# The last linear pass of a graph network kernel: one-hot expansion in source order and a scatter of runs, in place of a gather by edge

## The chip, the cores and the metric

One core of a Trainium2 chip runs one program. The metric is the device time in microseconds of that core. Before the change it is 5107.23 us (median of 3 runs, 5086.6 to 5107.46).

## The reference, cut to what matters

A graph has 3125 nodes with 128 float32 features, and 50000 edges (src, dst), sorted by dst. Four graph layers follow one another, each with `x = layernorm(x + layer(x))`. The change is in the last one:

```python
def _L3_gnn_ref(x, edge_index, W, b):
    src, dst = edge_index
    agg = jax.ops.segment_sum(x[src], dst, num_segments=3125)
    return relu((x + agg) @ W.T + b)
```

So each edge takes the 512-byte row of its source node and adds it to the row of its destination node.

## The kernel before

The nodes are cut into 25 blocks of 128 (node = 128 x block + local number). A sorting stage at the start places the edges into 432 chunks of 128 slots. All edges of a chunk have their destination in one block. Inside a destination block the edges are ordered by the block of their source, and those with one pair of blocks fill runs of 4 consecutive slots (`RUN = 4`). Empty slots are blank: their local numbers are -1, so their column or row of a one-hot matrix is zero. For each slot the kernel keeps `dloc` (local destination), `sloc` (local source) and `srcidx` (source row), and for each chunk `blkrow` (its destination block).

A second order, by source, exists for the backward half of the message layers: 126 groups (`NG`, 18 iterations of 7) of 128 lanes. A lane is a run, and all runs of a group have their sources in one block (`group_row`). `run_idx` gives the run of each lane. A backward stage gathers 128 runs of 4 rows, 2 KB each, builds four 128x128 one-hot matrices and accumulates four float32 products.

Work goes in this order: sort, pass A (linear, with counts), dense stages, pass B, dense stages, two message layers (each a loop over the chunks and then the backward stage `runs_by_source` on GpSimd/POOL, L730, with TensorE/PE at L1779), dense stages with the store of `table_y` (L582), pass C, two layer norms, pass D, the last dense stage and layer norm.

A linear pass (`linear`) has 27 iterations of 16 chunks. POOL gathers 128 rows of 512 bytes for each chunk by an indirect DMA (L681), at most 16 ahead. VectorE/DVE builds the chunk's one-hot matrix from `dloc` (L1196, two chunks to a semaphore step). PE multiplies it with the gathered rows into PSUM (L1724), and DVE adds the product to `acc` (L1184). Ahead of pass D, SP stores the nodes to `table_x3` in 4 DMAs (L586), POOL waits for them, and DVE clears `acc` (L1175); behind it one DVE instruction adds `acc` to the nodes (L1458).

Each float32 product of 128x128 by 128x128 has two matmul records in the profile, so 864 records are the 432 chunks of a pass.

The initial DMAs of SP are, in order: keys, weights, bias rows, the blank rows of `hb_dram` (L502), blank records (L503, 5350 KB), the first edge features (L507); then 25 blanks of last chunks (L520). POOL follows with 25 scatters of blanks (L666), and then with the scatters of the records (L675).

Of the kernel before, what the change touches and what calls it, by code (L numbers as in the profile page):

```python
# [16 lines left out]
P = 128  # L17
# [26 lines left out]
assert NG <= P  # L44
CELLS = 32
# [47 lines left out]
def gnn_kernel(nc, src, dst, etype, x, ea, wpack, rows, out):  # L93
    ctx = ExitStack()
    with ctx:
# [3 lines left out]
        def sem(name):  # L99
            return ctx.enter_context(nc.semaphore(name))  # L100
# [7 lines left out]
        x3_dram = nc.dram_tensor("table_x3", (NPAD, D), F32).ap()  # L108
# [4 lines left out]
        hb_runs = hb_dram.rearrange("(n k) r -> n (k r)", k=RUN)  # L113

# [25 lines left out]
        run_idx = sb("run_of_lane", [P, NG], I32)  # L140
        last_run = sb("last_runs", [CELLS, NB], I32)
# [42 lines left out]
        lane_no = take(1)  # L184
        key_i = take(2 * EC).bitcast(I32).rearrange("p (k e) -> p k e", k=2)
# [78 lines left out]
        ot_bf = ot_sb.rearrange("p n f -> p (n f)").bitcast(BF16)[:, 0:4 * 2 * P].rearrange("p (n f) -> p n f", n=4)  # L264
        c6 = take(2 * TYPES).rearrange("p (k t) -> p k t", k=2)
# [8 lines left out]
        back_ps = psum[:, 0:NB * P]  # L274
# [58 lines left out]
        class Stage:  # L333
            def __init__(self, groups, taker):
# [8 lines left out]
            ("xT", GROUPS, "act"), ("aggT", GROUPS, "act"), ("h1", GROUPS, "act"),  # L343
# [7 lines left out]
            ("x2T", GROUPS, "act"), ("y", 2 * NB, "act"), ("r2", GROUPS, "act"), ("hT", GROUPS, "act"),  # L351
# [3 lines left out]
                 ["aggT", "agg2T", "x1T", "accT0", "accT1", "x2T", "hT"]}  # L355
# [43 lines left out]
        Y0 = [16 * SORT_ITERS] * SORT_GROUPS + [16]  # L399
# [37 lines left out]
        pass_d = Linear("d", 5, x3_dram, srcidx, stored=6 * STORED)  # L437
        acc_clear = {p: sem(f"clear{k}") for k, p in enumerate([pass_a, pass_b, *layers, pass_c, pass_d])}
# [41 lines left out]
        for p in [pass_a, pass_b, pass_c, pass_d]:  # L480
            counters += [p.added, p.mm]
        counters += [pass_b.turned_out, pass_b.c6]
# [8 lines left out]
        def _(sp):  # L491
# [10 lines left out]
            sp.dma_start(hb_dram[NS:NS + RUN, :], hb_blank[0:RUN, :]).then_inc(hb_blank_out, 16)  # L502
            sp.dma_start(rec_chunks[:, FULL:NCH, :], rec_blank.unsqueeze(1).to_broadcast([P, NCH - FULL, REC]))\  # L503
# [39 lines left out]

            for g0, g1 in TABLE_PARTS:
# [38 lines left out]
            for g0, g1 in TABLE_PARTS:  # L583
                b = slice(4 * g0, min(4 * g1, NB))
                sp.wait_ge(ready["hT"], g1)
                sp.dma_start(x3_dram.rearrange("(b p) f -> p b f", p=P)[:, b, :], nA[:, b, :]).then_inc(tables, 16)  # L586
# [10 lines left out]
        def _(pool):  # L597
# [33 lines left out]
            for j in range(4):  # L631
# [20 lines left out]
                      allow_small_or_imprecise_dtypes=True).then_inc(cell_consts, 1)  # L652
            pool.iota(run_no, [[1, P]], base=0, channel_multiplier=P,
# [66 lines left out]
            def runs_by_source(L):  # L720
                pool.wait_ge(groups_ready, 1)
                pool.wait_ge(hb_blank_out, 16)
# [14 lines left out]
            for L in layers:  # L737
                message(L)
                runs_by_source(L)
            for h in range(8):  # L740
                pool.wait_ge(y_out[h], Y0[h] + 16 * len(range(h, NB, 8)))
            linear(pass_c)
            linear(pass_d)
# [3 lines left out]
        def _(act):  # L747
# [65 lines left out]
            act.wait_ge(cell_consts, 12)  # L813
# [53 lines left out]
            evacuate("xT", nB)  # L867
            evacuate("aggT", nC)
# [67 lines left out]
            evacuate("r2", nC)  # L936
            norm(2)
            norm(3)
            evacuate("hT", nB)
# [5 lines left out]
        def _(dve):  # L945
# [12 lines left out]
            dve.wait_ge(cell_consts, 12)  # L958
# [183 lines left out]
            link(dve.tensor_scalar(run_idx[:, :], banks[4][:, 0:NG], float(BLANK_RUN), None, ALU.add))  # L1142
# [763 lines left out]
```

## Time and profile before

| | us |
|---|---|
| median of 3 runs | 5107.23 |
| range of the 3 runs | 5086.6 to 5107.46 |
| the profiled execution, its own time | 5126.93 |
| its span, first to last instruction | 5125.2 |
| mean granted clock of PE | 0.691 of full speed |

The rows below are from the profiled execution. PE is TensorE's matmul, PEld its weight load, DVE VectorE, ACT ScalarE, POOL GpSimd, SP SyncE; a q behind a name is that engine's own queue of instructions. A group is all instructions of one line, operation and shape: how many, how long in total, mean ns of one, then the idle time of the engine just ahead of them and what ended it. `PEclk` is the granted share of PE's full clock: 0.50 is 1.2 GHz and 1.00 is 2.4 GHz; a value between is a mean over a stretch with both. `DMA` is the mean busy share of the 16 DMA engines.

### The profile page before, as it was taken

The page shows a single profiled execution, that of the slowest core. Times are in us where ns is not written, and L with a number is a line of the kernel's source. Part 1 is how long each engine was busy: PE and PEld are TensorE (multiplying, and loading weights), DVE is VectorE, ACT ScalarE, POOL GpSimd, SP SyncE. Part 2 cuts the span into 40 slices and gives each one's busy share as a digit, 9 for nine tenths or more (in the row PEclk, how much of TensorE's full clock was granted, in tenths as well). Part 3 has the DMA queues.
Part 4 walks back from the last instruction along what each step waited for, and adds up shares of the span by engine and source line. Part 5 has one row for each costly group of instructions (what it writes and reads, how often), then busy time and mean ns, then how long its engine had stood idle before and what let it go on. Part 6 is the DMA issues. An engine that isn't in the chain of part 4 may idle for free.

```text
span 5125.2 us, 85285 instructions
## 1 busy us (share of the span) xinstructions
PE 3589.5 (70%) x18258; PEld 2826.5 (55%) x18259; DVE 2678.8 (52%) x8970; ACT 1089.9 (21%) x2631; POOL 3187.7 (62%) x3298
## 2 busy tenths in 40 slices
PE   6976657888899997677776767776787444344444
PEld 4765546777778886455456645554765333233333
DVE  6333345666435554777774477776442444544433
ACT  2321110000011113333336623332751000100001
POOL 1067777777357774577765467775624777467772
PEclk9998885555555555788888978887986555555555
DMA  3033332222311113677786567778633112321113
GB/s 114 8 119 132 130 114 68 52 53 53 34 40 52 53 52 29 174 182 183 188 165 170 142 172 183 183 185 153 188 77 108 52 53 52 33 59 52 52 52 31
DMA packets 471922, 511.52 MB, mean 100 GB/s; under 512 B 117733, under 2 KB 383134, under 8 KB 471727
## 3 DMA queue, kind: packets, MB, share of 16 engines
q0 software_dynamic: 138144, 348.28, 27.9%
q1 hardware_dynamic: 333712, 162.40, 13.3%
q8 instruction: 36, 0.59, 0.0%
q14 instruction: 30, 0.25, 0.0%
HBM read 368.30 MB, written 142.14 MB: 100 GB/s over the span
## 4 chain that ended last, share of the span: by engine, by line
PE 32%; POOL 19%; issue 18%; DMA 13%; DVE 11%; DVEq 4%; ACT 2%; POOLq 1%; ACTq 0%; SPq 0%
PE psum L1724 11%; POOL arena L681 10%; POOL records L675 7%; DMA arena<-table_x,gather_index_ring 3%; DMA arena<-table_uw,gather_index_ring 3%; PE psum L1716 3%; DVE arena L1184 3%; DMA arena<-table_y,gather_index_ring 3%; DVEq L1187 2%; DMA arena<-backward_messages,run_of_lane 2%; PE psum L1720 2%; PE psum L1680 2%; PE psum L1678 2%; PE psum L1698 2%; POOL arena L730 2%
## 5 line engine op out<-in xcount | busy, mean ns | idle before, releaser
L1724 PE MATMUL psum<-arena 128*128 128x128 f32 x3456 | 1184.3, 472 | 629.1 <-DMA arena<-table_x,gather_index_ring 322.8
L1184 DVE TENSOR_TENSOR arena<-arena,psum 128x128 f32 (+1 forms) x2844 | 816.2, 287 | 1049.4 <-PE psum L1724 724.8
L1724 PEld LDWEIGHTS psum<-arena 128*128 128x128 f32 x3456 | 872.0, 328 | 744.8 <-DVE arena L1184 539.8
L681 POOL DMA_INDIRECT arena<-table_uw,gather_index_ring x864 | 876.1, 1014 | 508.4 <-issue 233.0
L681 POOL DMA_INDIRECT arena<-table_y,gather_index_ring x432 | 408.7, 946 | 262.9 <-DMA table_y<-arena 114.7
L681 POOL DMA_INDIRECT arena<-table_h,gather_index_ring x432 | 407.9, 944 | 239.6 <-issue 115.8
L675 POOL DMA_INDIRECT records<-arena,sort_index_ring x392 | 380.9, 972 | 258.9 <-DVE arena L1084 140.3
L681 POOL DMA_INDIRECT arena<-table_x,gather_index_ring x432 | 409.8, 949 | 195.9 <-issue 105.1
L681 POOL DMA_INDIRECT arena<-x_in_rows,gather_index_ring x432 | 425.8, 986 | 140.7 <-issue 117.3
L1754 PE MATMUL psum<-arena 128*128 128x128 f32 x1728 | 340.9, 325 | 186.2 <-ACT arena L910 174.7
L1744 PE MATMUL psum<-arena 128*128 x2592 | 464.0, 322 | 0.0
L1754 PEld LDWEIGHTS psum<-arena 128*128 128x128 f32 x1728 | 254.1, 212 | 280.9 <-DVE arena L1184 237.5
L1196 DVE TENSOR_SCALAR arena<-iota,dst_local 128x128 f32<-128x128 f32 x1304 | 324.7, 302 | 118.4 <-issue 118.3
L1736 PE MATMUL psum<-ident,arena 128*128 128x128 f32 x868 | 220.6, 343 | 213.0 <-issue 110.2
L1744 PEld LDWEIGHTS psum<-arena 128*128 128x128 bf16 x2592 | 290.2, 112 | 109.1 <-issue 3.1
L902 ACT ACTIVATE arena<-psum 128x256 bf16<-128x256 f32 x434 | 166.3, 383 | 810.3 <-PE psum L1736 806.6
L754 ACT ACTIVATE arena<-psum 128x512 f32<-128x512 f32 (+1 forms) x91 | 47.8, 556 | 1359.5 <-PE psum L1663 1225.1
L1779 PE MATMUL psum<-arena 128*128 128x128 f32 x2016 | 284.4, 294 | 73.5 <-ACT arena L775 47.4
L730 POOL DMA_INDIRECT arena<-backward_messages,run_of_lane x252 | 248.3, 985 | 139.7 <-issue 64.5
L1267 DVE TENSOR_TENSOR arena<-arena 128x512 f32<-128x512 f32 x432 | 297.1, 688 | 46.8 <-DMA arena<-table_uw,gather_index_ring 32.1
L1280 DVE TENSOR_TENSOR arena<-arena,psum 128x512 f32<-128x512 f32 x432 | 294.5, 682 | 32.0 <-PE psum L1744 30.7
L1779 PEld LDWEIGHTS psum<-arena 128*128 128x128 f32 x2016 | 253.0, 199 | 105.0 <-ACT arena L775 74.0
(270 smaller groups left out, 5312.8 us busy)
## 6 DMA issues: line engine op xcount, KB each, us to landing
backward_messages<-arena SPq DMA_DIRECT2D x108, 516.0 KB
arena<-records SPq DMA_DIRECT2D x108, 512.0 KB, 4.4
arena<-table_uw,gather_index_ring POOLq DMA_INDIRECT x864, 3.1
arena<-ea_in_rows SPq DMA_DIRECT2D x98, 128.0 KB, 2.4
table_y<-arena SPq DMA_DIRECT2D x25, 384.0 KB, 2.3
arena<-x_in_rows,gather_index_ring POOLq DMA_INDIRECT x432, 2.6
arena<-table_h,gather_index_ring POOLq DMA_INDIRECT x432, 2.5
arena<-table_y,gather_index_ring POOLq DMA_INDIRECT x432, 2.5
```

The source lines that it names most:

```text
L675: pool.indirect_dma_start(out=rec_dram, out_offset=bass.IndirectOffsetOnAxis(ap=srow[:, e:e + 1], axis=0), in_=staging[:, e, :], in_offset ...
L681: pool.indirect_dma_start(out=gat_sb[:, n, k, 0:wide], out_offset=None, in_=rows, in_offset=bass.IndirectOffsetOnAxis(ap=gring[:, 2 * n + ...
L730: pool.indirect_dma_start(out=hb_in[:, g % BACK_GROUPS, :], out_offset=None, in_=hb_runs, in_offset=bass.IndirectOffsetOnAxis(ap=run_idx[: ...
L1184: dve.tensor_tensor(slot, slot, ps, ALU.add).then_inc(p_added, 1)
L1196: last = dve.tensor_scalar(onehot[:, n % 4, k, :], iota128[:, :], dloc[:, bass.ds(col, 1)], cw[:, bass.ds(col, 1)] if p.weighted else None ...
L1267: dve.tensor_tensor(pre[:, n % 2, :, :].rearrange("p k (d f) -> p k d f", d=2), gat_sb[:, n, :, :].rearrange("p k (d f) -> p k d f", d=2), ...
L1280: dve.tensor_tensor(pre[:, n % 2, :, :], pre[:, n % 2, :, :], pre_ps[n % 4][:, :].rearrange("p (k f) -> p k f", k=2), ALU.add).then_inc(L. ...
L1724: last = pe.matmul(sum_ps[n % 2][:, k * 256:k * 256 + D], onehot[:, n % 4, k, :], gat_sb[:, n, k, 0:D], start=True, stop=True)
L1736: last = pe.transpose(tr_ps[n % 2][:, k * P:(k + 1) * P], onehot[:, n % 4, k, :], ident[:, :])
L1744: last = pe.matmul(pre_ps[n % 4][:, k * 2 * D:(k + 1) * 2 * D], ot_bf[:, n % 4, k * P:(k + 1) * P], piece[:, bass.ds(blks[2 * n + k], 1), ...
L1754: last = pe.matmul(sum_ps[n % 2][:, k * D:(k + 1) * D], onehot[:, n % 4, k, :], hid[:, n, k, 0:D], start=True, stop=True)
L1779: last = pe.matmul(banks[g][:, 0:D], back_hot[:, (2 * g + e // 2) % 7, e % 2, :], hb_rows[:, g, e, 0:D], start=e == 0, stop=e == RUN - 1)
```

## The change

Pass D no longer gathers. It is made in two parts. Part one goes through the 126 groups in source order. For a group, SP loads the local source numbers of its 512 edges (2 KB) once to each of the 128 partitions; DVE compares them with the partition's number, which gives the one-hot matrices of 4 x 128 edges; PE multiplies each with the group's block of nodes; ACT copies the 128x512 result out of PSUM; POOL scatters it as 128 runs of 2 KB to `source_rows` in DRAM, which is in chunk order. Part two goes through the 432 chunks: SP loads 8 chunks at a time (512 KB, six slots), DVE makes the one-hots from `dloc`, and PE accumulates all products in PSUM, which holds the 25 blocks. PE reads block numbers into registers for each 7 groups and each 8 chunks. Seven DVE adds then take the sums out.

The local source numbers are prepared earlier: four transposes of `sloc` behind pass A (stage "list"), a store to DRAM, 126 small indirect gathers by POOL between the last backward stage and pass C, four transposes behind the stage "r2" (stage "lanes") and a store. A DMA at the start fills all of `source_rows` with blanks (432 x 128 rows of 512 bytes, 28.3 MB), second in SP's order behind `hb_dram`'s. The store of `table_x3` is gone.

```diff
@@ SP
             sp.dma_start(hb_dram[NS:NS + RUN, :], hb_blank[0:RUN, :]).then_inc(hb_blank_out, 16)
+            sp.dma_start(xs_chunks, hb_blank[:, 0:D].unsqueeze(1).to_broadcast([P, NCH, D])).then_inc(hb_blank_out, 16)
...
-                sp.dma_start(x3_dram.rearrange("(b p) f -> p b f", p=P)[:, b, :], nA[:, b, :]).then_inc(tables, 16)
...
+            def load_lanes(p, i, g):
+                sp.dma_start(lane_in[:, g, :], lanes_of_group[bass.ds(i * BACK_GROUPS + g, 1), :].to_broadcast([P, RUN * P]))\
+                    .then_inc(p.lanes_in[g], 16)
+            def load_rows(p, s, chunk):
+                sp.dma_start(rows_in[:, s * SLOT:(s + 1) * SLOT, :], xs_chunks[:, bass.ds(chunk, SLOT), :])\
+                    .then_inc(p.rows_in[s], 16)
...
+                sp.wait_ge(p.src_hot, START + NG)
+                for g in range(BACK_GROUPS):
+                    sp.wait_ge(p.sent[g], p.sent0 + 16 * BACK_ITERS)
+                for s in range(SLOTS):
+                    load_rows(p, s, s * SLOT)
+                with sp.Fori(0, WIDE_ITERS - 1) as j:
+                    for s in range(SLOTS):
+                        sp.wait_ge(p.mm, START + j * WIDE_PAIRS + (SLOT // 2) * (s + 1))
+                        load_rows(p, s, (j + 1) * WIDE + s * SLOT)
@@ POOL
+            pool.wait_ge(meta_in, LISTED)
+            for g in range(NG):
+                pool.indirect_dma_start(
+                    out=src_lanes[:, g * RUN:(g + 1) * RUN], out_offset=None, in_=list_dram,
+                    in_offset=bass.IndirectOffsetOnAxis(ap=run_idx[:, g:g + 1], axis=0)).then_inc(lanes_in_order, 16)
             for h in range(8):
                 pool.wait_ge(y_out[h], Y1[h])
             linear(pass_c)
-            linear(pass_d)
+                for g in range(NG):
+                    n, i = g % BACK_GROUPS, g // BACK_GROUPS
+                    pool.wait_ge(p.rows_out, START + g + 1)
+                    pool.indirect_dma_start(
+                        out=xs_dram, out_offset=bass.IndirectOffsetOnAxis(ap=run_to[:, g:g + 1], axis=0),
+                        in_=src_rows_sb[:, n, :], in_offset=None).then_inc(p.sent[n], 16)
@@ ACT
+                        act.wait_ge(p.rows_mm, START + i * BACK_GROUPS + (g + 1))
+                        act.wait_ge(p.sent[g], i * 16 + p.sent0)
+                        act.activation(src_rows_sb[:, g, :], banks[g], ACT.Copy).then_inc(p.rows_out, 1)
@@ DVE
-            linear(pass_d)
-            dve.tensor_tensor(nC, acc[:, :, 0:D], nA, ALU.add).then_inc(ready["hT"], 1)
+                        dve.wait_ge(p.lanes_in[g], i * 16 + (p.lanes_in0[g] + 16))
+                        dve.wait_ge(p.rows_mm, START + i * BACK_GROUPS + (g - 6))
+                        dve.tensor_scalar(src_hot[:, g, :], lane_in[:, g, :], lane_col[:, 0:1], None, ALU.is_equal)\
+                            .then_inc(p.src_hot, 1)
+                dve.memset(total_ps, 0.0).then_inc(acc_clear, 1)
+                    for n in range(WIDE_PAIRS):
+                        dve.wait_ge(p.mm, START + i * WIDE_PAIRS + (n - 3))
+                        for k in range(2):
+                            last = dve.tensor_scalar(onehot[:, n % 4, k, :], iota128[:, :],
+                                                     dloc[:, bass.ds(i * WIDE + (2 * n + k), 1)], None, ALU.is_equal)
@@ PE
+            pe.wait_ge(lanes_in_order, 16 * NG)
+            groups("lanes", emit_lanes)
             linear(pass_c)
-            linear(pass_d)
+                        for e in range(RUN):
+                            last = pe.matmul(banks[g][:, e * D:(e + 1) * D], src_hot[:, g, e * P:(e + 1) * P],
+                                             p.nodes[:, bass.ds(blks[g], 1), :].rearrange("p a f -> p (a f)"),
+                                             start=True, stop=True)
+                        pe.wait_ge(p.rows_in[s], i * 16 + (p.rows_in0[s] + 16))
+                                last = pe.matmul(at.rearrange("p a f -> p (a f)"), onehot[:, n % 4, k, :],
+                                                 rows_in[:, s * SLOT + c + k, :], start=False, stop=False,
+                                                 skip_group_check=True)
```

## Rows read from the trace of the kernel before

**Rows 1.** the page: span, and POOL and granted clock in 40 slices of 128 us

```profile
span 5125.2 us, 85285 instructions
...
POOL 1067777777357774577765467775624777467772
PEclk9998885555555555788888978887986555555555
```

**Rows 2.** busy time by stretch: us, PE, PEld, DVE, ACT, POOL, PEclk, DMA share, GB/s

```profile
4499.00:5058.00 559.00, 258.84 (x864) 200.71 (x864) 220.28 (x922) 0.00 (x0) 409.77 (x432) 0.50 0.24 51
...
2740.00:2860.00 120.00, 99.96 (x738) 88.51 (x736) 57.49 (x185) 97.54 (x279) 90.97 (x93) 1.00 0.72 203
...
2300.00:2600.00 300.00, 219.11 (x1266) 152.64 (x1265) 230.38 (x686) 97.03 (x212) 213.78 (x210) 0.85 0.76 184
```

**Rows 3.** groups by shape between 4500 and 5125 us

```profile
L681 POOL DMA_INDIRECT arena<-table_x,gather_index_ring x432 | 409.8, 949 | 195.9 <-issue 105.1 <-DMA table_x<-arena 64.5 <-DVE gather_index_ring L1179 14.9
L1724 PE MATMUL psum<-arena 128*128 128x128 f32 x864 | 258.8, 455 | 346.5 <-DMA arena<-table_x,gather_index_ring 322.8 <-DVE arena L1184 22.0 <-DVE arena L1196 1.7
...
L1196 DVE TENSOR_SCALAR arena<-iota,dst_local 128x128 f32<-128x128 f32 x432 | 104.8, 286 | 39.5 <-issue 39.5
...
L754 ACT ACTIVATE arena<-psum 128x512 f32<-128x512 f32 x12 | 7.1, 598 | 602.5 <-PE psum L1663 571.8 <-PE psum L1680 30.7
```

**Rows 4.** timeline at both ends of pass D: start us, us

```profile
4488.91 6.50 DVE L1364 TENSOR_SCALAR arena<-arena,small 128x128 f32<-128x128 f32 x25
...
4499.43 0.95 POOL L681 DMA_INDIRECT arena<-table_x,gather_index_ring  x1 [64.54 <-DMA table_x<-arena]
...
5039.59 0.94 POOL L681 DMA_INDIRECT arena<-table_x,gather_index_ring  x1 [0.30 <-issue]
...
5054.84 3.49 DVE L1458 TENSOR_TENSOR arena<-arena 128x3200 f32<-128x3200 f32 x1
```

**Rows 5.** timeline of POOL between 3762 and 3916 us

```profile
3762.27 1.01 POOL L730 DMA_INDIRECT arena<-backward_messages,run_of_lane  x1 [0.30 <-issue]
3877.96 0.95 POOL L681 DMA_INDIRECT arena<-table_y,gather_index_ring  x1 [114.68 <-DMA table_y<-arena]
...
3914.81 0.94 POOL L681 DMA_INDIRECT arena<-table_y,gather_index_ring  x1 [17.18 <-PE psum L1724]
```

**Rows 6.** groups by shape, backward stage of layer 0 (2720 to 2900 us)

```profile
L1779 PE MATMUL psum<-arena 128*128 128x128 f32 x1008 | 141.1, 292 | 38.1 <-ACT arena L775 23.8 <-DVE arena L1318 13.0
```

**Rows 7.** waits, of the first 60 us and of the whole span: us, times, longest

```profile
PE psum L1474 <- DMA bias_spread<-rows_in: 13.7, 1, 13.7
...
PE psum L1736 <- issue: 110.2, 52, 2.6
```

**Rows 8.** busy time by stretch, columns as in the second group

```profile
1700.00:1750.00 50.00, 47.65 (x207) 42.90 (x206) 27.19 (x126) 7.69 (x20) 37.81 (x41) 0.50 0.19 52
3850.00:3860.00 10.00, 10.00 (x32) 5.91 (x32) 0.00 (x0) 6.99 (x16) 0.00 (x0) 1.00 0.75 299
```

**Rows 9.** DMA issues: KB each, median us from issue to landing

```profile
arena<-records SPq DMA_DIRECT2D x108, 512.0 KB, 4.4
...
records<-arena SPq DMA_DIRECT2D x1, 5350.5 KB, 27.3
arena<-backward_messages,run_of_lane POOLq DMA_INDIRECT x252, 3.8
...
table_h<-arena SPq DMA_DIRECT2D x3, 512.0 KB, 3.2
```

**Rows 10.** instructions that write or read `records`: ns min/median/max, first and last start

```profile
L675 POOL DMA_INDIRECT records<-arena,sort_index_ring x392: 956/960/3227, 276.7 to 775.8; - x196
...
L520 SPq DMA_DIRECT2D records<-arena x25: 340/340/352, 70.9 to 104.3; - x25
L666 POOL DMA_INDIRECT records<-arena,last_runs x25: 909/913/1110, 106.6 to 136.0; - x25
L503 SPq DMA_DIRECT2D records<-arena x1: 402/402/402, 6.8 to 6.8; - x1
```

More of the change, by code:

```diff
@@ L44 @@
 assert NG <= P
+SLOT = 8
+SLOTS = 6
+WIDE = SLOT * SLOTS
+WIDE_ITERS = NCH // WIDE
+WIDE_PAIRS = WIDE // 2
+LIST_PARTS = 4
+LIST = NCH // LIST_PARTS
+assert NCH % WIDE == 0 and LIST_PARTS * LIST == NCH and LIST <= P
 CELLS = 32
@@ L542, in _ @@
             load_fields(NCH, NCH - BODY)
+            sp.wait_ge(S["list"].out, S["list"].end)
+            sp.dma_start(list_dram[0:BLANK_RUN, :].rearrange("(n c l) k -> c n (l k)", n=LIST_PARTS, l=RUNS),
+                         list_rows[0:LIST, :, :]).then_inc(meta_in, 16)
+            sp.dma_start(list_dram[BLANK_RUN:BLANK_RUN + 1, :], src_lanes[0:1, 0:RUN]).then_inc(meta_in, 16)
             for g0, g1 in TABLE_PARTS:
@@ L867, in _ @@
             evacuate("xT", nB)
+            st = S["list"]
+            for k in range(LIST_PARTS):
+                act.wait_ge(st.mm, st.mm0 + k + 1)
+                act.activation(list_rows[0:LIST, k, :], banks[k][0:LIST, 0:P], ACT.Copy).then_inc(st.out, 1)
             evacuate("aggT", nC)
@@ L936, in _, with expanded @@
             evacuate("r2", nC)
+            st = S["lanes"]
+            for e in range(RUN):
+                act.wait_ge(st.mm, st.mm0 + e + 1)
+                act.activation(lane_rows[0:NG, e, :], banks[e][0:NG, 0:P], ACT.Copy).then_inc(st.out, 1)
             norm(2)
             norm(3)
+            def expanded(p):
+                with act.Fori(0, BACK_ITERS) as i:
+                    for g in range(BACK_GROUPS):
+                        act.wait_ge(p.rows_mm, START + i * BACK_GROUPS + (g + 1))
+                        act.wait_ge(p.sent[g], i * 16 + p.sent0)
+                        act.activation(src_rows_sb[:, g, :], banks[g], ACT.Copy).then_inc(p.rows_out, 1)
+            expanded(pass_d)
             evacuate("hT", nB)
@@ L1394, in _ @@
             linear(pass_a)
+            dve.memset(src_lanes[0:1, 0:RUN], -1.0).then_inc(ready["list"], 1)
             link(dve.tensor_copy(outdeg[:, :], count_ps[:, 0:NB]))
@@ L1786, in _, with emit_list @@
             linear(pass_a)
+            def emit_list(g, bank):
+                return pe.transpose(bank[0:LIST, 0:P], sloc[:, g * LIST:(g + 1) * LIST], ident[:, :])
+            pe.wait_ge(ready["list"], 1)
+            groups("list", emit_list)
             turn("aggT", acc, ready["aggT"])
@@ L1845, in _, with emit_lanes @@
             node_rows("r2", [(nB, wrs[:, :])], l2_row[0:1, :])
-            linear(pass_c)
-            linear(pass_d)
-            pe.wait_ge(ready["hT"], GROUPS + 1)
+            def emit_lanes(e, bank):
+                return pe.transpose(bank[0:NG, 0:P], src_lanes.rearrange("p (g e) -> p e g", e=RUN)[:, e, :],
+                                    ident[:, :])
+            pe.wait_ge(lanes_in_order, 16 * NG)
+            groups("lanes", emit_lanes)
+            pe.wait_ge(S["lanes"].out, S["lanes"].end)
```

127 lines of the change are left out of this document (108 added, 19 removed).

## The prediction

> **What bounds the kernel now.** I read the page first. Its span is the total to which every saving is applied, and its slices show that the last fifth of the span looks alike: POOL seven tenths busy or more, PE's clock at its lower level [rows 1]. The busy times by stretch say the same of pass D: in 559 us POOL is busy 410 us, PE 259 at 1.2 GHz, DVE 220, and the DMA engines are used to 0.24 [rows 2]. The groups by shape then give the unit. A gather keeps POOL busy for 949 ns and the next one follows 0.30 us later, "issue", so the step is 1.25 us, and 432 x 1.25 = 540 us [rows 3, 5]. The idle time of PE ends with the arrival of a gather (323 of 347 us) [rows 3]: PE waits for POOL, not for DVE. The timeline at the edges dates the pass. The nodes are ready when the last normalization ends at 4488.91 + 6.50 = 4495.4, the first gather starts at 4499.4, and the sum is there at 5054.84 + 3.49 = 5058.3 [rows 4]. So 562.9 us can be attacked; 540 of them are POOL's issue of gathers. Pass C has the same step and stays.
>
> **What is removed.** All 432 gathers, the 432 additions on DVE, the store of the table (4 us between 4495.4 and 4499.4), the clear of `acc`, hidden behind that store, and the one addition of 3.5 us. In total 562.9 us, against which part one, part two and three edges are set.
>
> **Part one, 126 groups.** A group costs each engine the following.
> - POOL: one scatter instead of 3.4 gathers. With the gathers' step, 1.25 us; the scatters of the records take 960 ns, alike [rows 5, 10].
> - PE: four products. At 1.2 GHz a product takes 258.8 / 432 = 0.60 us [rows 3], so 2.40 for the group; at 2.4 GHz the backward stage shows 141.1 / 504 = 0.28 [rows 6], so 1.12.
> - ACT: one copy of 128x512, 0.60 us [rows 3]. DVE: a comparison of 512 columns; at the 3.49 us for 3200 columns it is 0.56 [rows 4], at four times L1196's 286 ns 1.14 [rows 3]. Both lie below the others.
> - DMA: 256 KB in and 256 KB out, 524 KB. The backward stage moves rows of 2064 bytes at 203 GB/s with a share of 0.72, thus 282 GB/s when full [rows 2]; the store of `table_y`, rows of 3072 bytes, 299 at 0.75, thus 399 [rows 8]. All at 282 gives 1.86 us a group, all at 399 gives 1.31, and loads at the one and scatters at the other 0.93 + 0.66 = 1.59.
>
> Seven buffers let these overlap, so the slowest one sets the step: DMA at 1.59 to 1.86 if PE has its full clock, PE at 2.40 if not. The clock is the choice to be made. The backward stage, with the same four products every 1.27 us, has 1.00 throughout; the message loop, PE busy 219 of 300 us, has 0.85, so it falls back at times [rows 2]. Here PE at full clock would be busy 1.12 of 1.7 us, 0.66, a little less than in the message loop. I take the full clock for two thirds of the groups: 2/3 x 1.63 + 1/3 x 2.40 = 1.88 us, 237 us for the part. The bounds are 1.31 (165 us) and 2.40 (302 us).
>
> The Trainium skill (DMA: Bandwidth & Descriptors, Where 436 GB/s comes from) sets about 358 GB/s as the limit between HBM and SBUF; by that price a group is an estimated 1.46 us and the part 185 us. No row here reaches it with 2 KB rows.
>
> **Part two, 432 chunks in 54 slots of 8.** PE: 8 products, 2.27 us at 2.4 GHz and 4.80 at 1.2. Each slot begins with 8 reads of block numbers into registers. The message loop shows what they cost: PE stands still on "issue" for 110.2 / 52 = 2.1 us where it reads 16 [rows 7], so I add 1.06 for 8. At the lower clock the queue ahead of PE can hide them. That gives 3.30 and 4.80 us. DVE needs 8 x 0.29 = 2.3 us [rows 3], and the DMA 524 KB at 282 GB/s, 1.86 us: both below PE. The sums stay in PSUM, so nothing waits for an addition. With PE busy 2.27 of 3.30 us at full clock, 0.69, I take the same mixture: 2/3 x 3.30 + 1/3 x 4.80 = 3.80 us, 205 us. The bounds are 2.29 (124 us, reads hidden, DVE's pace) and 5.86 (316 us, cold and nothing hidden).
>
> **Edges.** Fill of part one: the lane loads wait for all nodes; landing about 3 us, comparison 0.6, products 2.4, copy 0.6, together 7 us. Turn: SP waits for every scatter before it loads a row, so 0.95 to issue, 3.8 to land, 4.4 for the first 512 KB [rows 9], 9 us; the clearing of PSUM lies under it. End: seven adds for one, 5 us. Sum of the new pass: 7 + 237 + 9 + 205 + 5 = 463 us, 100 less than 562.9.
>
> **What the preparation costs.** The 126 small gathers are queued on POOL between the last backward gather (3762.27) and pass C, and PE waits for them too. POOL was idle there until 3877.96, 114.7 us [rows 5]. 126 x 1.25 = 157.5, so pass C's first gather starts at 3763.6 + 157.5 = 3921.1. This isn't a delay of 43 us: before, POOL sent 16 gathers and then waited until 3914.81 for PE, which was still in "r2" [rows 5]. Now PE is through with "r2" and "lanes" when the first rows arrive, the 17th gather starts at 3921.1 + 20 = 3941.1, and pass C, bound by POOL, shifts by 26 us. Stage "list" adds 0 to 3 us behind pass A (four copies of ACT under 0.60 each, partly under DVE's work); I take 2. "lanes" lies in POOL's shadow and costs nothing; without that, 3 us. The two constants more on POOL at the start are below 1 us.
>
> The blanks, 28.3 MB, are 54 times 512 KB, and a store of that size and layout lands in 3.2 us [rows 9], so at most 173 us. Queued behind them are the blank records, the first edge features and SP's wait ahead of its 25 blanks. The blank records landed 27.3 us after 6.8 [rows 9, 10]; with the blanks 207. Then 34 us for SP's 25 (70.9 to 104.3) and 34 for POOL's 25 with landing: 275, and the first record is scattered at 276.7 [rows 10]. At 282 GB/s it is 202. I take 0; the cover is the sorting on PE and DVE, and each us beyond 276.7 would count in full.
>
> **Sum.** -100 + 26 + 2 = -72 us. The profiled execution took 5126.9, about 20 more than the median of the runs: 5055 in its terms, and 5107.2 - 72 = 5035 for the median.
>
> **Rivals.**
> - **Full clock throughout.** The backward stage keeps 1.00 with the same products [rows 2]. Part one 126 x 1.59 = 200, part two 54 x 3.30 = 178, edges 21: 399, so -164 + 28 = -136, 4971. Chance 0.21. With part one at 1.31 and part two at DVE's pace it would be 165 + 124 + 21 = 310, -225, 4882: 0.03.
> - **Lower clock in one part.** Part one 302 and the rest as forecast: 528, net -7. Part two 259: 517, net -18. About 5095, no change to be told. 0.11.
> - **Lower clock throughout.** Pass B keeps PE busy 47.7 of 50 us and has 0.50 all the same [rows 8]. Then 302 + 259 + 21 = 582, +19 + 28 = +47, 5154. Chance 0.12; against it stands that the backward stage, with nothing but such products, has the full clock. The Trainium skill (TensorE: Matmul & The Clock Gate, HAM oscillation) has the clock drop each time a DMA wait outlasts a tile's products; by that rule part one would end here. The 0.85 of the message loop bears it out in part.
> - **One row read 128 times.** Every lane load takes all its bytes from one 2 KB place in DRAM. The only such loads before are the four of `bias_spread`, 64 KB each: PE waited for them until 13.7 us [rows 7]. SP issues them from 3 us on, behind 2.1 MB of weights, which need about 7 us at 300 GB/s; so 256 KB took up to 3.6 us beyond. At 3.6 us a group part one is 454 us, the pass 680, net +145: 5252, slower. It decides from a group step of (562.9 - 28 - 21 - 205) / 126 = 2.45 us. For it: nothing else measures it. Against it: those loads may have landed well before 13.7, behind the weights' last bytes. Chance 0.10.
>
> **Chances and range.** Forecast 0.43, its own range 4990 to 5080. A change under 0.5%, some 25 us, can't be told from none here. Faster: 0.43 + 0.21 + 0.03 = 0.67, and 0.01 of the one-part case. Same 0.11, slower 0.21. The range 4925 to 5165 takes in the full clock and the lower clock; it leaves out the row read 128 times and what lies beyond the bounds, under 2 in 10.
>
> **What would show it.** In the profile after: 126 scatters at a step near 1.9 us, with the copies of ACT, and DMA near full; then PE busy with stops of 1 us each 8 chunks; PEclk between 0.7 and 0.9 in both. The first gather of pass C near 3921, its 17th near 3941. The first record scatter still near 277. The prediction is wrong if a lane load takes longer than 2.4 us when they follow one another, if PE stays at 0.50, if POOL's scatters of 2 KB take well over 1 us, or if the sort starts late.

## The result, and the profile after

The changed kernel takes 4884.64 us, the median of 4 runs (4867.97 to 4889.95); the kernel before took 5107.34 beside it (4 runs, 5086.6 to 5110.46). The ratio is 0.9574, with an interval from 0.9549 to 0.9599: 222.7 us less. The forecast was 5035, in a range from 4925 to 5165. The direction was right, the size was three times too small, and the time lies below the range, close to the 4882 that had been written down with a chance of 0.03.

The profiled execution took 4882.18 us, so it may be set against the 5126.9 of before. First the page: the span, POOL, the granted clock and the rate in 40 slices of 122 us; [rows 1] answer to them.

```profile
span 4880.4 us, 87232 instructions
...
POOL 0157777777717777277777546777657777773720
PEclk9999895555555555688888898888889655555997
...
GB/s 296 64 105 133 130 124 80 52 53 53 50 28 50 52 53 52 53 171 187 189 186 169 169 132 179 188 190 189 174 164 140 83 53 52 52 53 36 400 277 98
```

The slices that held pass D had POOL at seven tenths and the clock at 0.5. Slices 38 and 39 are the new pass: the rate is 400 and 277 GB/s, the clock's digit is 9, and POOL has nothing to do after the first part. In the first slices the blanks show as 296 GB/s. The two parts by stretch come next (us, PE, PEld, DVE, ACT, POOL busy, granted clock, DMA share, GB/s); the first row of [rows 2] is what they replace.

```profile
4516.10:4682.40 166.30, 130.05 (x991) 124.25 (x989) 64.12 (x130) 74.56 (x125) 125.07 (x125) 0.92 0.99 381
4689.80:4812.00 122.20, 111.50 (x864) 101.88 (x864) 96.78 (x424) 0.00 (x0) 0.00 (x0) 0.99 0.81 225
```

Part one has a step of 166.3 / 125 = 1.33 us a group instead of 1.88, part two 122.2 / 54 = 2.26 us a slot instead of 3.80. The groups by shape, from 4505 to 4810 us, say what each engine did (busy us, mean ns of one, idle before and its releasers), and the waits from 4508 to 4690 who waited for whom (us in total, times, longest).

```profile
L2006 PE MATMUL psum<-arena 128*128 x1008 | 133.7, 296 | 82.2 <-DVE arena L1579 69.9 <-ACT arena L1048 9.2 <-issue 2.4
L834 POOL DMA_INDIRECT source_rows<-arena,run_written_by_lane x126 | 126.2, 1001 | 109.6 <-ACT arena L1048 77.0 <-issue 32.6
L2022 PE MATMUL psum<-arena 128*128 128x128 f32 x848 | 109.7, 283 | 23.3 <-DMA arena<-source_rows 12.7 <-DVE arena L1587 6.9 <-issue 0.2
L1587 DVE TENSOR_SCALAR arena<-iota,dst_local 128x128 f32<-128x128 f32 x429 | 97.7, 284 | 31.3 <-PE psum L2022 31.2
L1048 ACT ACTIVATE arena<-psum 128x512 f32<-128x512 f32 x126 | 75.3, 598 | 101.2 <-DMA source_rows<-arena,run_written_by_lane 65.0 <-PE psum L2006 36.2
L1579 DVE TENSOR_SCALAR arena<-arena,lane_number 128x512 f32<-128x512 f32 x126 | 63.1, 501 | 101.1 <-DMA arena<-src_local_by_group 93.7 <-PE psum L2006 7.0
```

```profile
DVE arena L1579 <- DMA arena<-src_local_by_group: 93.7, 114, 3.6
...
POOL source_rows L834 <- ACT arena L1048: 77.0, 20, 68.4
...
ACT arena L1048 <- DMA source_rows<-arena,run_written_by_lane: 65.0, 95, 2.0
...
POOL source_rows L834 <- issue: 32.6, 106, 0.6
```

In part one DVE waits for lane loads 114 times and ACT for scatters 95 times: both ends of the chain wait for transfers. But POOL is close behind. Of its 77.0 us, 68.4 are the one wait ahead of the first scatter; in the part itself it waits 8.6, and 125.1 busy + 32.6 issue + 8.6 = 166.3. So DMA and POOL's issue are within 6% of each other as the bound. In part two PE's only long wait, 12.7 us, is the turn.

PE has a cost in part one too: once for each 7 groups it reads 7 block numbers into registers, and the instruction is slow there (ns min/median/max).

```profile
L1999 PEldq TENSOR_LOAD <-block_of_group x18: 1070/2434/3536, 4508.3 to 4665.3; - x18
```

In this execution PE's queue covers nearly all of it: PE stands on "issue" for 2.4 us in part one.

**Where the 244.8 us of the spans went.** The nodes are ready at 4508.1 (4495.4 before), the first scatter starts at 4516.1, the last at 4682.4, part two's products run from 4689.8 to 4812.2, and the sums are there after the seven adds:

```profile
4810.18 1.86 PEld L2022 LDWEIGHTS psum<-arena 128*128 128x128 f32 x16 [0.27 <-issue]
4812.27 3.88 DVE L1594 TENSOR_TENSOR arena<-psum,arena 128x512 f32<-128x512 f32 x7 [1.53 <-PE psum L2022]
```

The pass thus takes 308.1 us instead of 562.9, -254.8. From the last backward gather to the nodes it is 32.6 longer, and what follows the pass 2.7 shorter. The remaining -19.9 lie ahead of the last backward gather (3742.4 instead of 3762.3), in code that hardly changed; the kernel before varies by 24 us between its own runs, and the execution that was profiled was a long one. The two traces part in the two message layers, whose code is the same: their first gather starts at 2074.7 and 2075.4, their last at 3568.9 and 3548.8. Against the medians, 222.7 us are the change.

The preparation, by the instructions' rows (ns min/median/max, first and last start):

```profile
L822 POOL DMA_INDIRECT arena<-src_local_by_run,run_of_lane x126: 940/944/3627, 3743.6 to 3905.6; - x126
```

```profile
L755 POOL DMA_INDIRECT records<-arena,sort_index_ring x392: 956/960/4239, 276.4 to 776.4; - x196
...
L564 SPq DMA_DIRECT2D records<-arena x25: 340/340/353, 128.6 to 162.0; - x25
L746 POOL DMA_INDIRECT records<-arena,last_runs x25: 909/913/1089, 165.6 to 195.0; - x25
L547 SPq DMA_DIRECT2D records<-arena x1: 98452/98452/98452, 6.5 to 6.5; - x1
```

[Rows 10] answer to the second fence. The first record is scattered at 276.4 instead of 276.7: the blanks cost nothing, although SP's 25 small stores start 58 us later and POOL's 25 scatters 59.

### The profile page after: what moved, and what is told of

The parts are those of the page before. It is cut to its first block, busy times and chain, and to the rows that moved or that the text cites. A ratio compares the mean times of both kernels' runs of the same rounds, so it can differ in the third digit from the quotient of the medians.

```text
span 4880.4 us, 87232 instructions
## 1 busy us (share of the span) xinstructions
PE 3554.8 (73%) x19274; PEld 2837.3 (58%) x19275; DVE 2621.6 (54%) x8615; ACT 1167.5 (24%) x2765; POOL 3029.4 (62%) x3120
## 4 chain that ended last, share of the span: by engine, by line
PE 32%; issue 17%; POOL 17%; DVE 14%; DMA 12%; DVEq 5%; ACT 2%; POOLq 0%; ACTq 0%; SPq 0%
PE psum L1861 10%; POOL records L755 7%; POOL arena L761 5%; DMA arena<-table_y,gather_index_ring 4%; DVE arena L1300 3%; PE psum L1853 3%; DMA arena<-src_local_by_group 3%; POOL arena L822 2%; DVEq L1303 2%; PE psum L1857 2%; DVE arena L1396 2%; DVE arena L1383 2%; DMA arena<-backward_messages,run_of_lane 2%; PE psum L2022 2%; PE psum L1835 2%
## 5 line engine op out<-in xcount | busy, mean ns | idle before, releaser
L1861 PE MATMUL psum<-arena 128*128 128x128 f32 x2592 | 925.6, 478 | 292.9 <-DMA arena<-table_y,gather_index_ring 274.7
L1300 DVE TENSOR_TENSOR arena<-arena,psum 128x128 f32 (+1 forms) x2412 | 691.6, 287 | 779.2 <-PE psum L1861 487.0
L1861 PEld LDWEIGHTS psum<-arena 128*128 128x128 f32 x2592 | 671.0, 329 | 351.2 <-DVE arena L1300 271.2
L1891 PE MATMUL psum<-arena 128*128 128x128 f32 x1728 | 332.1, 319 | 176.4 <-ACT arena L1009 159.0
L1891 PEld LDWEIGHTS psum<-arena 128*128 128x128 f32 x1728 | 247.1, 206 | 270.7 <-DVE arena L1300 234.6
L1001 ACT ACTIVATE arena<-psum 128x256 bf16<-128x256 f32 x434 | 166.3, 383 | 803.7 <-PE psum L1873 795.2
L1916 PE MATMUL psum<-arena 128*128 128x128 f32 x2016 | 281.4, 290 | 76.1 <-ACT arena L870 49.0
L1643 PE MATMUL psum<-arena 128*128 128x256 f32 x784 | 213.6, 419 | 136.0 <-DVE arena L1196 97.2
L1916 PEld LDWEIGHTS psum<-arena 128*128 128x128 f32 x2016 | 247.9, 195 | 109.6 <-ACT arena L870 77.9
L1009 ACT ACTIVATE arena<-arena 128x512 f32<-128x512 f32 x432 | 269.4, 624 | 86.6 <-DVE arena L1396 86.5
L1873 PEld LDWEIGHTS psum<-ident,arena 128*128 128x128 f32 x868 | 111.8, 163 | 286.3 <-issue 161.1
```

What stands on the lines that cost most here:

```text
L1009: act.activation(hid[:, n, :, 0:2 * D], pre[:, n % 2, :, :], ACT.Relu).then_inc(L.relu, 1)
L1300: dve.tensor_tensor(slot, slot, ps, ALU.add).then_inc(p_added, 1)
L1861: last = pe.matmul(sum_ps[n % 2][:, k * 256:k * 256 + D], onehot[:, n % 4, k, :], gat_sb[:, n, k, 0:D], start=True, stop=True)
L1873: last = pe.transpose(tr_ps[n % 2][:, k * P:(k + 1) * P], onehot[:, n % 4, k, :], ident[:, :])
L1891: last = pe.matmul(sum_ps[n % 2][:, k * D:(k + 1) * D], onehot[:, n % 4, k, :], hid[:, n, k, 0:D], start=True, stop=True)
L1916: last = pe.matmul(banks[g][:, 0:D], back_hot[:, (2 * g + e // 2) % 7, e % 2, :], hb_rows[:, g, e, 0:D], start=e == 0, stop=e == RUN - 1)
```

## The experiments

A repeat of the changed kernel on another chip comes first, since single executions are compared below.

> The changed kernel as it is, on the same chip as the next runs. Ratio to the kernel before near 0.957. Part one took 166, 168 and 176 us in three profiles of unchanged code for it; 165 to 177 here, part two 122 to 123.

It took 4889.17 us (4 runs), the kernel before 5110.55, ratio 0.9578 (0.9549 to 0.9607). Part one took 167.8 us and part two 122.9: the two parts repeat within 1.5 us.

**Part one: bytes, rows or POOL?** The lane load fetches its 2 KB twice, 512 KB a group, into a buffer of its own.

```diff
-sp.dma_start(lane_in[:, g, :], lanes_of_group[bass.ds(i * BACK_GROUPS + g, 1), :].to_broadcast([P, RUN * P]))
+sp.dma_start(lane_two[:, g, :, :], lanes_of_group[bass.ds(i * BACK_GROUPS + g, 1), :].unsqueeze(1).to_broadcast([P, 2, RUN * P]))
```

> Every lane load of part one brings its 2 KB row twice to each partition (512 KB instead of 256; only the first copy is used). In the changed kernel a group takes 1.33 us from scatter to scatter. Theory 'bytes' (the DMA engines are full at some 400 GB/s and set the step): 786 KB a group, 1.97 us, so part one takes 80 us more, 246 instead of 166. Rival 'issue' (POOL's step of 1.27 us sets it, DMA full by coincidence): at 400 GB/s the same 1.97 us would have to show, so it predicts a rise only beyond 1.33 x 400 / real limit; if the limit of the engines were the skill's 435 GB/s or more, 1.8 us or less, +60 us. The prediction's own theory on the clock (full clock only for two thirds of the time at a PE load of 0.7) expects PEclk well under 0.8 here, as PE is busy less than half; if the clock stays over 0.8, that theory falls.

It took 4984.47 us (2 runs), 0.9724 of the 5126.03 of before beside it. The stretch of part one, columns as above:

```profile
4537.50:4780.40 242.90, 171.04 (x1000) 151.59 (x1000) 63.00 (x125) 74.84 (x125) 122.28 (x125) 0.84 1.02 397
```

The step went from 1.33 to 1.94 us: 256 KB more cost 0.61 us, 430 GB/s at the margin. The transfers set the step, not POOL. The edit doubles the packets of a load with its bytes, so it can't tell the two apart; the experiment with bf16 below, with fewer bytes in the same packets, can. PE had as many products in a part 1.5 times as long, and its granted clock was still 0.84.

Next, the 128 partitions take 128 different 2 KB rows of `table_uw` in place of one.

```diff
-sp.dma_start(lane_in[:, g, :], lanes_of_group[bass.ds(i * BACK_GROUPS + g, 1), :].to_broadcast([P, RUN * P]))
+sp.dma_start(lane_in[:, g, :], uw_dram[0].rearrange("(n k) f -> n (k f)", k=2)[g * P:(g + 1) * P, :])
```

> The lane loads read 128 different rows of 2 KB (of the table of message layer 0) instead of one row 128 times; so the one-hots of part one are wrong and its products are of other values, the work is the same. If reading one place 128 times is neither dear nor cheap, the step stays at 1.33 us (part one 166 us, +-5). If a repeated row were cheap and the 400 GB/s were owed to it, the step rises to 1.6 to 1.86 us, part one +34 to +66 us. If it were dear, the step falls to POOL's 1.27.

4929.49 us (one run); part one took 23.5 us longer than in the changed kernel, more than an equal price allows and less than the 34 to 66 of a dear one:

```profile
4536.60:4726.40 189.80, 135.11 (x993) 131.76 (x991) 67.18 (x131) 74.75 (x125) 124.64 (x126) 0.86 0.91 336
```

The waits of part one (4538 to 4726) and PE's reads of block numbers say why:

```profile
DVE arena L1579 <- PE psum L2006: 104.3, 108, 7.2
...
PE psum L2006 <- issue: 43.5, 16, 5.6
...
DVE arena L1579 <- DMA arena<-table_uw: 6.3, 9, 1.1
```

```profile
L1999 PEldq TENSOR_LOAD <-block_of_group x18: 1072/3346/6905, 4529.6 to 4708.2; - x18
```

DVE hardly waits for the lane loads any more (6.3 us for 88.5 in the changed kernel) but for PE, and PE stands on "issue" 16 times, 43.5 us in all, each time between one set of 7 groups and the next, where it reads block numbers. So PE set this step, and 336 GB/s is what was asked for, not what such rows can give. One row read 128 times isn't dear by this, as it moved at 381 GB/s; whether different rows are dearer was asked once more, with 128 rows of 2064 bytes of `backward_messages`, the rows of the stage from which the rate of 282 GB/s had come. They lie one behind the other there, while that stage gathers scattered ones. In both experiments the same seven sets of 128 rows come round in each iteration.

```diff
+sp.dma_start(lane_in[:, g, :], hb_runs[g * P:(g + 1) * P, :])
```

> As e2, but each partition's lane load is a row of 2064 bytes of the backward messages (its first 2048 are used), so the rows are those from which the prediction took 282 GB/s. The products are of other values. e2's rows of 2048 bytes gave a step of 1.52 us. If rows of 2064 bytes really move at 282 GB/s, the load takes 0.94 us and with the scatter's 0.66 the step is 1.6 to 1.9. If the 282 was no limit, but a rate asked for by POOL's gathers divided by a share that doesn't measure how full the engines are, the step stays at 1.52, +-0.05.

4888.93 us, with the kernel before at 5102.53:

```profile
4518.90:4687.30 168.40, 127.14 (x993) 122.34 (x992) 65.96 (x130) 74.73 (x125) 127.36 (x126) 0.92 0.98 379
```

The step is 1.35 us, for 1.33 in the changed kernel and 1.34 in its repeat, at 379 GB/s, and DVE waits for these loads again (58.2 us). It is below the 1.52 that was expected, because 1.52 came from the run in which PE set the step. Rows of 2064 bytes, all different, move as fast as one repeated, so 282 GB/s was no limit for loads of such rows.

**Part two: the register reads.** The products take fixed blocks, and no number is read.

```diff
-blks = nc.values_load_multi_w_load_instructions(blkrow[0:1, bass.ds(i * WIDE + s * SLOT, SLOT)], ...)[1]
+blks = [(s * SLOT + c) % NB for c in range(SLOT)]
```

> PE reads no block numbers in part two: the chunks go to fixed blocks (so the sums land in wrong blocks; same number of products). The prediction's price, 1.06 us for 8 reads: part two falls from 122 us by 54 x 1.06 = 57. The rival, reads hidden behind the products that PE has queued: it falls by 54 x 0.2 = 11 us or less.

4883.48 us (one run). Part two went from 122.4 to 98.4:

```profile
4712.20:4810.60 98.40, 98.40 (x863) 98.40 (x864) 93.13 (x424) 0.00 (x0) 0.00 (x0) 0.98 1.16 280
```

PE is busy for all of it and waits for nothing, so a product back to back costs 98.4 / 432 = 0.228 us, and eight reads cost 24.0 / 54 = 0.44 us on the path. The reads themselves, in the changed kernel (ns min/median/max):

```profile
L1823 PEldq TENSOR_LOAD <-block_of_chunk x81: 1102/2192/2370, 1456.9 to 3536.8; - x81
L2013 PEldq TENSOR_LOAD <-block_of_chunk x54: 588/592/617, 4681.5 to 4809.3; - x54
```

One instruction reads all eight, 0.59 us. The first row mixes two prices for the same 16 numbers. In the kernel before, pass B comes first and the message loop of layer 0 second:

```profile
L1686 PEldq TENSOR_LOAD <-block_of_chunk x27: 1102/1106/1296, 1457.3 to 1977.1; - x27
L1686 PEldq TENSOR_LOAD <-block_of_chunk x27: 1105/2272/2554, 2078.7 to 2680.2; - x27
```

A read of 16 lasts 1.11 us in the one and 2.27 in the other, so the price depends on the stage; why isn't known. On the same chip the unchanged code (next run) took 4912.58, 29.1 us more than this one, of which 24.1 lie in part two and 8.0 in part one: the 24 us reach the end, as near as two single executions tell.

The counterpart, reading them twice, told nothing:

```diff
+blks = nc.values_load_multi_w_load_instructions(blkrow[0:1, bass.ds(i * WIDE + s * SLOT, SLOT)], ...)[1]
```

> PE reads the 8 block numbers of each slot twice in part two, the first result unused. The prediction's price: +57 us. The rival (hidden while PE's queue holds products): the second 8 reads find less cover, so between 0 and 57 us; under 20 us says that the cover is about as long as both.

The compiled program has 87232 instructions, as the changed kernel: the second reads fell away, and this is a third execution of the changed kernel. It took 4912.58 us, with part one at 176.1 (362 GB/s) and part two at 122.5. PE stands on "issue" for 15.1 us in this part one, for 2.4 in the first profile. So part one varies by some 10 us with nothing changed, with PE's reads of block numbers, and part two by less than 1.

Sixteen numbers in one read, for two slots, on top of the version with bf16 below:

```diff
+if s % 2 == 0:
+    both = nc.values_load_multi_w_load_instructions(blkrow[0:1, bass.ds(i * WIDE + s * SLOT, 2 * SLOT)], ...)[1]
+blks = both[(s % 2) * SLOT:(s % 2 + 1) * SLOT]
```

> e9 with the block numbers of part two read 16 at a time for two slots. A read instruction for 8 takes 0.59 us and one for 16 takes 1.10 in the traces. If the instruction's own time counts, less 0.15 us hidden, two slots lose 0.95 instead of 0.88: part two stays at 122 us, +-3. If each read has a fixed stop (as the prediction's 1.06 us for 8 from a stop of 2.1 us for 16 would not have it either), part two falls by about 54 x 0.2 = 11 us.

4850.4 us (4 runs), ratio 0.9506 (0.949 to 0.9522).

```profile
L2021 PEldq TENSOR_LOAD <-block_of_chunk x27: 1102/1109/1132, 4643.3 to 4774.0; - x27
```

27 x 1.109 = 29.9 us against 54 x 0.592 = 32.0: in this part the read costs mostly by the number, 0.065 us each. Part two took 124.9 us against 122.0 without it, no gain, as expected.

**The clock.** Each one-hot of part two is made a second time, into scratch, so that DVE sets the pace and PE waits for it.

```diff
+dve.tensor_scalar(ot_sb[:, n % 4, k * P:(k + 1) * P], iota128[:, :],
+                  dloc[:, bass.ds(i * WIDE + (2 * n + k), 1)], None, ALU.is_equal)
```

> In part two DVE makes each one-hot twice (the first into a scratch tile), so a slot of 8 chunks costs DVE 16 x 0.24 = 3.9 us instead of 1.9 and DVE becomes the bound: part two 54 x 3.9 = 211 us instead of 122. PE is then busy 1.9 of 3.9 us, under half. The prediction held that the clock falls for a third of the time at a load of 0.7; by it PEclk is 0.8 or less here, and part two is still DVE's 211 us, as even the lower clock's 4.8 us would only be reached in part. If the clock stays at 1.00, then a load of half in products alone holds it, and the prediction's mixture had no ground.

4914.77 us (one run); part two:

```profile
4673.60:4842.10 168.50, 137.34 (x864) 110.75 (x864) 166.55 (x848) 0.00 (x0) 0.00 (x0) 0.98 0.58 163
```

DVE was full, 3.12 us a slot, and the granted clock stayed at 0.98 with the same products spread over 168 us. The part was expected at 211 us: a one-hot lasts 0.285 us as in [rows 3], but back to back they overlap and one follows each 166.55 / 848 = 0.196 us.

**The blanks.** A second set of 28 MB is stored to a tensor of its own, behind the first.

```diff
+sp.dma_start(more_blanks.rearrange("(c p) f -> p c f", p=P), hb_blank[:, 0:D].unsqueeze(1).to_broadcast([P, NCH, D])).then_inc(hb_blank_out, 16)
```

> A second 28.3 MB of blanks is written at the start, to another tensor, behind the first. In the changed kernel SP could issue its 25 small blanks at 128.6 us; the second lot adds about 100 us (28.3 MB at 280 GB/s). Then POOL's 25 start near 265 and end near 298, and the first record is scattered at about 298 instead of 276.4: +21 us in the whole, if the cover is as the prediction has it. If the whole +100 us show, there was no cover; if nothing shows, the engines are faster than 280 GB/s for it or the wait isn't what holds the scatters.

```profile
L757 POOL DMA_INDIRECT records<-arena,sort_index_ring x392: 956/960/3223, 296.0 to 794.8; - x196
...
L566 SPq DMA_DIRECT2D records<-arena x25: 340/341/353, 226.7 to 260.2; - x25
L748 POOL DMA_INDIRECT records<-arena,last_runs x25: 909/913/1089, 262.7 to 292.1; - x25
```

POOL's 25 scatters end 97.1 us later than in the changed kernel (292.1 for 195.0), and the first record is scattered at 296.0, 19.6 us late. The cover was thus 77.5 us thick, and what lies beyond it still shows when pass A begins, 18.5 us late (801.9 for 783.4). Yet the kernel took 4874.02 us (2 runs), ratio 0.9563 (0.9498 to 0.9627), no longer than the changed kernel. Pass B started at 1414.0, for 1416.1 in the changed kernel. Between pass A and pass B lies a dense stage; from 1380 to 1415 us it looks like this, in the changed kernel and then here:

```profile
1380.00:1415.00 35.00, 34.54 (x117) 27.10 (x118) 0.00 (x0) 4.46 (x8) 0.00 (x0) 0.50 0.15 47
```

```profile
1380.00:1415.00 35.00, 32.48 (x197) 25.76 (x196) 6.86 (x10) 9.91 (x20) 0.94 (x1) 0.99 0.16 48
```

The same stage ran at the lower clock in the one and at the full one in the other. That gave the 20 us back, in this execution. It isn't the work of the second set of blanks: in the experiment with doubled one-hots, whose code is the changed kernel's up to part two, the clock of this stretch rose as well (1.00 between 1380 and 1398, for 0.50), and pass B started at 1399.1. Whether a dense stage gets the full clock was not steered by anything tried here.

**What bounded the kernel before.** In the kernel before, pass D adds up in PSUM, as the change does, and keeps its gathers.

```diff
-last = pe.matmul(sum_ps[n % 2][:, k * 256:k * 256 + D], onehot[:, n % 4, k, :],
-                 gat_sb[:, n, k, 0:D], start=True, stop=True)
+at = total_ps.rearrange("p (b f) -> p b f", b=NB)[:, bass.ds(blks[2 * n + k], 1), :].rearrange("p a f -> p (a f)")
+last = pe.matmul(at, onehot[:, n % 4, k, :], gat_sb[:, n, k, 0:D], start=False, stop=False, ...)
```

> The kernel before with one part of the change alone: pass D keeps its gathers, but PE accumulates in PSUM over all blocks and DVE adds nothing to acc. POOL's issue bounds the pass, so no change: pass D 563 us as before, +-3, ratio 1.00. If the additions or DVE's share of the loop took part in the bound, it falls by more than 5 us.

5106.59 us (10 runs), ratio 0.9993 (0.997 to 1.0015), no change.

```profile
L681 POOL DMA_INDIRECT arena<-table_x,gather_index_ring x432: 940/944/1014, 4486.0 to 5024.2; - x144
```

538.2 / 431 = 1.25 us a gather, as before. The sums in PSUM alone are worth nothing; the gathers were the bound.

**The preparation.** The small gathers get a buffer of their own, and POOL issues 36 behind pass A, 60 behind pass B and 30 behind the first backward stage.

```diff
+src_lanes = sb("src_lanes_held", [P, NG * RUN])[:, :]
+small_gathers(0, 36)     # behind pass A
+small_gathers(36, 96)    # behind pass B
+if L.m == 0:
+    small_gathers(96, NG)
```

> The 126 small gathers go into a buffer of their own and are issued where POOL is idle: 36 behind pass A (73 us idle), 60 behind pass B (84 us), 30 behind the first backward stage (55 us). If POOL's issue of them is all that shifts pass C, then pass C begins as in the kernel before and the time falls by the 32 us that the traces show between the last backward gather and the end of pass C; the prediction had 26. If PE's wait for them or the stage 'lanes' counts too, it stays at 26 or less. If their landing or issue delays another stage, the gain is given back there: each of the three places then shows it as a later first gather of the next pass.

4850.18 us (4837.38 to 4868.73), ratio 0.9496 (0.9454 to 0.9538). From the last backward gather to the end of pass C's gathers it is 671.6 us in the kernel before, 704.3 in the changed one, 703.0 in its repeat, and 672.9 here: the 32 us are back, and all of the cost was that these gathers stood there. Their new places cost little: pass B starts 0.5 us later than in the changed kernel (1416.6 for 1416.1) and the first message loop 2.1 (2077.5 for 2075.4). The last backward gather was 8.4 us later (3750.8 for 3742.4), in the message layers, which vary by more than that. This is the best version of the study, 39 us below the changed kernel on the same chip (4889.17), of which 32 are explained; the next two versions, built on it, can't be told from it. With lane numbers in bf16 on top, 128 KB a lane load:

```diff
-lane_dram = nc.dram_tensor("src_local_by_group", (NG * RUN, P), F32).ap()
+lane_dram = nc.dram_tensor("src_local_by_group", (NG * RUN, P), BF16).ap()
```

> As the last one, and the local source numbers are stored and loaded in bf16 (they are -1 to 127, exact), so a lane load is 128 KB and a group moves 393 KB. At 400 GB/s that is 0.98 us, below POOL's 1.27. If the bytes set the step, part one falls to POOL's pace, 159 us, 7 to 17 less than with float32; if DMA packets count rather than bytes (256 a group either way), it stays at 166 to 176.

4853.14 us, ratio 0.9509 (0.948 to 0.9539), the same as without bf16.

```profile
4470.90:4634.90 164.00, 123.62 (x993) 119.81 (x991) 67.51 (x127) 74.73 (x125) 125.63 (x125) 0.92 0.83 291
```

A quarter of the bytes less takes 3.7 us off 167.7, in one execution; the version with reads of 16 has it too, at 163.8. The packets are as many as before, and the DMA share fell from 0.99 to 0.83, so it is bytes more than packets that fill the engines. They now have room, and POOL's scatters at 1.31 us (125.6 busy, 32.3 issue, 5.8 of waiting in 164.0) hold the step: the two bounds lie as close as the waits had said.

## Why the prediction was wrong, point by point

- **The bound of before: right.** The pass was POOL's issue of gathers, and taking the additions off DVE, and PE's waits for them, changed nothing.
- **The clock in both parts: wrong, about 59 us.** I took the lower clock for a third of both parts, 0.25 us a group and 0.50 a slot, because PE would be busy less than in the message loop. The rows have 0.92 and 0.99, and 0.98 with PE waiting for DVE. The nearest row was the backward stage, the same product from the same kinds of operands at 1.00 (0.95 over the whole stage, 2720 to 2880), and it should have outweighed an estimate made from busy shares. But pass D of before has such products too, at 0.50, and what makes the difference between the two stages wasn't tested: that the clock is full in the new pass is measured, not explained. Part one did have the lower clock for about a sixth of its time (0.92 as a mean of 1.00 and 0.50), but the transfers set its step.
- **The rule on the clock was misread.** The Trainium skill (TensorE: Matmul & The Clock Gate, HAM oscillation) describes a kernel in which each wait for DMA outlasts a tile's products, and the clock falls behind each. By the forecast's own numbers part one isn't that case, 1.12 us of products in a step of 1.63, nor was it measured so, PE busy 130 of 166 us; so 0.92 neither bears the rule out nor speaks against it. The 0.85 of the message loop doesn't bear it out either: between 2300 and 2600 us PE waited 44.0 us for ACT and 28.8 on "issue", and for no DMA.
- **The price of a byte: wrong, 0.30 us a group, 38 us.** 1.63 us had been taken for the transfers, 1.33 was measured. The step that failed is dividing a rate by the DMA share: 203 / 0.72 = 282 GB/s. A share below 1 doesn't say what the engines would move if asked for more; loads of the 2064-byte rows, with the scatters, went at 379 GB/s. In the sum 1.63 stood for the 1.59 to 1.86 that had been worked out, with no reason given. The upper estimate from [rows 8], 399, was the right one. By the Trainium skill's limit (DMA: Bandwidth & Descriptors, Where 436 GB/s comes from) the group was an estimated 1.46 us; the trace has 381 GB/s, reads and writes together, a little more than this.
- **The register reads: wrong, 1.06 us for 0.44, 33 us.** I took the stop of PE in the message loop, half of 2.1 us. There the read instruction itself lasts 2.27 us for 16 numbers; in pass B the same read lasts 1.11 and in part two 0.59 for 8, of which 0.44 shows on the path. The step that failed is carrying the price from one stage to another and halving it, with the rows of other stages there to be looked at. The reads of part one, 7 numbers for each 7 groups, had no price at all in the sum; they were hidden here, and cost up to 43.5 us of stops in the run with other rows.
- **The product: 0.28 us for 0.228, 0.42 us a slot, 23 us.** The busy time of [rows 6] comes from a stage in which PE also waits; a stage in which PE is full has the true one. (Eight at 0.28 are 2.24 us, which the 3.30 goes by, and not the 2.27 written beside it.)
- **Part two's sum** is then 8 x 0.228 + 0.44 = 2.26 us, 122 us. This is no test, as both terms come from one experiment and its difference; that an eight-number read lasts 0.59 us and shows at 0.44 is the independent part. Part one is 1.33 us, with the bytes at 381 GB/s and POOL at 1.26.
- **Edges: right,** 21 forecast, 308.1 - 166.3 - 122.2 = 19.6 measured.
- **The small gathers: right in place and kind, 26 forecast and 32 measured.** Pass C's first gather was forecast at 3921 with the last backward gather at 3762.3; it came at 3906.8 after 3742.4, 164.4 us later instead of 158.8. One instruction of 3.63 us and a gap of 3.1 make up the rest.
- **The blanks: right at nothing.** The blank records landed 121.2 us after their issue, behind the blanks, so 33.8 MB came to at least 280 GB/s; POOL's 25 scatters were through by 196, where 202 had been worked out at 282 GB/s and 275 from the landing of one store. The experiment with twice the blanks found the edge of the cover, 77.5 us further on.
- **One row read 128 times: no such cost.** This rival, 5252, had a chance of 0.10, and 256 KB read so move with the scatters at 381 GB/s.
- **The sum.** Clock -59, bytes -38, reads -33, product -23, edges -1, preparation +5: from -72 to -221, against a measured -222.7. Four errors of the same sign, each priced toward the dear bound; I had treated the case with all of them cheap as 0.03, as though they were independent. That this case, 4882, comes so near is in part luck: it has part two at 124 us with the reads hidden and DVE setting the pace at 2.29 us a slot, where in fact the reads show, DVE waits for PE, and DVE alone would need 8 x 0.196. (The chance of slower is 0.12 + 0.10 = 0.22, not 0.21.) The errors had one habit behind them, reading a price from a stage in which the thing measured wasn't the bound.

## What to carry to other kernels

A price taken from a stage where the resource waits for something else is only an upper one: look for the stretch, even 10 us long, in which it was the bound, and for the instruction's own duration before an idle time. Take the granted clock of a stage that has the same instructions at the same pace rather than one made up from busy shares, and price both levels, as nothing here says which one a new stage gets. A step that turns many small descriptors into few large rows moves the bound from the issuing engine to the bytes; here the two ended within 6% of each other, and from then on making one cheaper buys little by itself. And when an experiment moves a rate, look at who waited for whom before you call the new rate a limit.

## What the runs showed of the hardware

- 128 partitions reading one and the same 2 KB row cost no more than 128 different rows of 2064 bytes: 381 against 379 GB/s, with scatters of 256 KB beside them.
- A DMA on SP's queue behind one of 28.3 MB held SP itself for 98.5 us (its instruction's duration), so all later transfers of that queue were late, small ones too. With a second 28.3 MB this came twice, 98.5 and 97.8 us.
- The time of a register read depends on the stage: 8 numbers took 0.59 us in part two, 16 took 1.11 in pass B and 2.27 in the message loop, 7 took 1.07 to 3.5 in part one and up to 6.9 in the run with other rows. What it depends on is open. A second read of the same numbers is dropped from the program.
- One dense stage ran at either level of the clock from one execution to the next, 0.50 or 0.99 to 1.00 with the same code, worth some 20 us. Part two's one-hot products had 0.97 to 0.99 in every run and part one's 0.84 to 0.95, while pass D's before the change had 0.50. What decides it is open.
